# The row sums of y behind the output projection instead of in front of it

## The diff under test

In stage C of TensorE's program the projection now comes first, and both sums behind it. Nothing is changed on the other engines.

```diff
                 t.wait_ge(v_y, 2 * (r + 1))
+                if r == 0:
+                    t.wait_ge(v_wo, 20)
+                for hf in range(2):
+                    b = ring((*st, hf))
+                    for j in range(8):
+                        mm = t.matmul(p_ring[b][:], s_y[w % 2][:, TILE * j:TILE * (j + 1)],
+                                      s_wo[:, D * j + 512 * hf:D * j + 512 * (hf + 1)],
+                                      start=(j == 0), stop=(j == 7))
+                    mm.then_inc(pe_o, 1)
+                    busy[b] = (v_o, 2 * r + hf + 1)
                 if r >= 8:
                     t.wait_ge(v_ys, r - 7)
                 c0 = 2 * (r % 8)
...
                     mm = t.matmul(p_m[:, c0 + 1:c0 + 2], s_sq[:, TILE * j:TILE * (j + 1)], c_one,
                                   start=(j == 0), stop=(j == 7))
                 mm.then_inc(pe_ys, 1)
-                if r == 0:
-                    t.wait_ge(v_wo, 20)
-                for hf in range(2):
-                    b = ring((*st, hf))
-                    for j in range(8):
-                        mm = t.matmul(p_ring[b][:], s_y[w % 2][:, TILE * j:TILE * (j + 1)],
-                                      s_wo[:, D * j + 512 * hf:D * j + 512 * (hf + 1)],
-                                      start=(j == 0), stop=(j == 7))
-                    mm.then_inc(pe_o, 1)
-                    busy[b] = (v_o, 2 * r + hf + 1)
```

## The computation

```python
def _layernorm(y, gamma, beta):
    mu = jnp.mean(y, axis=-1, keepdims=True)
    var = jnp.mean(jnp.square(y - mu), axis=-1, keepdims=True)
    return (y - mu) * jax.lax.rsqrt(var + LN_EPS) * gamma + beta

# layer 0: gated linear attention, x is (1, 16384, 1024), 16 heads of 64
q, k, v = x @ Wq.T, x @ Wk.T, x @ Wv.T          # split into heads
a = sigmoid(x @ Wg.T)
def step(h, inp):
    h = a_t[..., None] * h + k_t[..., None] * v_t[..., None, :]
    y_t = jnp.einsum('bhd,bhde->bhe', q_t, h)
y = _layernorm(scan(step), gamma, beta)
attn = y @ Wo.T

x = x + attn(_layernorm(x))
x = x + ffn(_layernorm(x))      # (silu(x Wgate) * (x Wup)) Wdown, hidden 3072
```

## Baseline

| | |
|---|---|
| time, median of 3 (lowest to highest) | 952.65 us (952.27 to 955.19) |
| profiled execution | 953.36 us, span of its slowest core 951.8 us |
| TensorE busy | 870.5 us (91%) |
| VectorE busy | 342.4 us (36%) |
| ScalarE busy | 264.3 us (28%) |
| GpSimd busy | 123.2 us (13%) |
| granted TensorE clock, by core | 0.986 to 0.991 |

### Its profile

The page is one execution under the profiler, slowest core; times in us unless marked ns, Lnnn a source line. Parts: engine busy times, 40 slices in busy tenths (PEclk is TensorE's granted clock), DMA queues, the critical chain, the costliest instruction groups (busy, mean ns, idle before and its releaser), DMA issues.

```text
span 951.8 us, 16643 instructions; the slowest of 8 cores (946.2 to 951.8 us)
## 1 busy us (share of the span) xinstructions
PE 870.5 (91%) x6235; PEld 421.9 (44%) x6336; DVE 342.4 (36%) x603; ACT 264.3 (28%) x483; POOL 123.2 (13%) x118
## 2 busy tenths in 40 slices
PE   0688669999999999989999999999999999999998
PEld 0345224454455445544444444444444444444443
DVE  3514663376557636546622221122222211111111
ACT  1362114833663472245641111111111110000000
POOL 3000010031111112233112111111110000000000
PEclk9999879999999999999999999999999999999999
DMA  9994412344553424996239666465524002223222
GB/s 226 165 168 72 111 33 46 92 110 101 110 106 120 90 56 104 155 157 120 68 90 141 80 78 78 59 74 61 62 23 45 1 1 87 91 91 112 107 89 89
DMA packets 117390, 87.31 MB, mean 92 GB/s; under 512 B 96064, under 2 KB 98368, under 8 KB 117312
## 3 DMA queue, kind: packets, MB, share of 16 engines
q0 software_dynamic: 59712, 29.60, 25.5%
q1 hardware_dynamic: 57600, 56.63, 23.2%
HBM read 85.40 MB, written 19.40 MB: 110 GB/s over the span
## 4 chain that ended last, share of the span: by engine, by line
PE 79%; DMA 6%; issue 5%; DVE 4%; ACT 4%; POOL 1%; ACTq 0%; DVEq 0%; SPq 0%; POOLq 0%
PE p_r L530 31%; PE p_r L542 17%; PE p_r L418 11%; PE p_r L405 6%; PE p_r L383 5%; PE p_r L514 4%; DMA s_wgu<-wui 3%; DMA s_wg<-wgT 2%; ACT s_e L768 1%; DVE s_wo L650 1%; PE p_b L455 1%; ACT s_q L813 1%; PE p_r L435 1%; PE p_s L470 1%; ACT s_k L817 1%
## 5 line engine op out<-in xcount | busy, mean ns | idle before, releaser
L530 PE MATMUL p_r<-s_x2T,s_wgu 128*128 128x512 bf16 x1497 | 330.6, 379 | 9.3 <-DMA s_wgu<-wui 5.8
L530 PEld LDWEIGHTS p_r<-s_x2T,s_wgu 128*128 128x128 bf16 x1536 | 149.4, 98 | 186.7 <-issue 7.8
L542 PE MATMUL p_r<-s_wd,s_hff 128*128 128x512 bf16 x752 | 165.1, 379 | 2.0 <-DVE s_hff L723 1.1
L723 DVE SCALAR_TENSOR_TENSOR s_hff<-p_r,s_act 128x512 bf16<-128x512 f32 x96 | 66.4, 692 | 249.9 <-PE p_r L530 239.6
L844 ACT ACTIVATE s_act<-p_r 128x512 f32<-128x512 f32 x96 | 57.2, 597 | 246.4 <-PE p_r L530 246.3
L542 PEld LDWEIGHTS p_r<-s_wd,s_hff 128*128 128x128 bf16 x768 | 75.1, 98 | 92.0 <-issue 1.6
L383 PE MATMUL p_r<-s_wg,s_xT 128*128 128x512 bf16 x279 | 69.3, 398 | 25.8 <-DMA s_wg<-wgT 14.0
L981 POOL TENSOR_TENSOR s_xr<-s_xr,s_bw 128x1024 f32<-128x1024 f32 x16 | 34.0, 2125 | 348.8 <-DMA s_xr<-xs 332.3
L731 DVE TENSOR_TENSOR s_x<-p_r,s_x 128x512 f32<-128x512 f32 x32 | 22.1, 692 | 144.9 <-PE p_r L542 144.9
L405 PE MATMUL p_r<-s_wv,s_xT 128*128 128x512 bf16 x280 | 65.5, 391 | 7.5 <-DVE s_wo L650 4.9
L418 PE MATMUL p_r<-s_xT,s_wk 128*128 128x512 bf16 (+1 forms) x312 | 63.0, 357 | 1.4 <-issue 1.1
(11 more groups left out here) (81 smaller groups left out, 688.7 us busy)
## 6 DMA issues: line engine op xcount, KB each, us to landing
s_xr<-xs SPq DMA_DIRECT2D x18, 512.0 KB, 6.5
x2d<-s_xr SPq DMA_DIRECT2D x16, 512.0 KB, 4.8
s_x<-x2d SPq DMA_DIRECT2D x16, 512.0 KB, 3.2
out<-s_x SPq DMA_DIRECT2D x16, 512.0 KB, 2.6
s_x<-xs SPq DMA_DIRECT2D x14, 512.0 KB, 5.5
s_wgu<-wgi POOLq DMA_DIRECT2D x24, 256.0 KB, 6.9
s_wgu<-wui POOLq DMA_DIRECT2D x24, 256.0 KB, 7.9
s_wd<-wdi POOLq DMA_DIRECT2D x8, 768.0 KB, 11.2
```

What stands on the lines that cost most here:

```text
L530: mm = t.matmul(p_ring[b][:], s_wgu[hc % 4][:, at_w + TILE * j:at_w + TILE * (j + 1)], s_x2T[:, 2048 * j + 512 * t4:2048 * j + 512 * (t4 + ...
L542: mm = t.matmul(p_ring[b][:], s_hff[hc][:, TILE * ts:TILE * (ts + 1)], s_wd[:, D * hc + 512 * hf:D * hc + 512 * (hf + 1)], start=(hc == 0) ...
L723: v.scalar_tensor_tensor(s_hff[hc][:, 512 * t4:512 * (t4 + 1)], p_ring[bank[(*st, 0)]][:], SCL * SCL, s_act[i % 2][:], ALU.mult, ALU.mult) ...
```

## Measured

Run time went up by 2.4%.

The changed kernel takes 976.3 us (median of 4, 972.65 to 978.77) against 953.19 us before: 1.0236 times as long, interval 1.02 to 1.0273, about 23 us.

What follows compares the result with a forecast made beforehand. TensorE was taken to bound the stretch where the change acts. Terms 5 + 10 + 8 - 1.3 gave about 22 us, some absorbed by later waits for weights, so 18 us more: 970.5 us, range 961 to 979.

Steps and rivals of the forecast that it cites:

- 8 plain rounds: Tiles behind the projection: one free bank, one tile of 1.78 us, then about 0.6 us standing still each, 5 us.
- rounds with short decay-sum tiles behind the projection: Some four rounds where short tiles already wait for the drain: they cover little, about 2.5 us each, 10 us.
- last four rounds: ScalarE loads a table of 1.28 us inside the chain: about 1.9 us each, 8 us.
- wait for the squares gone: TensorE's wait for the squares at the sums goes away: 1.3 us saved in total.
- the cover: Short decay-sum tiles behind the sums cover little of the chain, so about 2.5 us each.
- The existing wait of 1.0 us for this drain: Before the change, short decay-sum tiles already wait for the projection's drain, four times, 1.0 us in all.
- Absorption by later waits: Later waits for weights absorb some of about 22 us, leaving a forecast of 18 us more.
- The strongest way to the other side: Tiles behind each projection mostly find their bank free: only 1.3 us gain remains, about 951.5 us; within 0.3%: chance 0.04.

## Afterwards

### Why the forecast was right in direction and size, and where its terms were off

The forecast was 970.5 us, slower, with 961 to 979 as its range; measured were 976.3 us. The main cause is the one it named. Two of the three PSUM banks through which all tiles go are held by the projection until VectorE has drained them, the drain needs the scale of the rows, and the scale is worked out from the sums. With the sums in front, this chain ran under the projection's 3.6 us. With the sums behind, only one tile of 1.89 us covers it. TensorE waited 20.6 us for the drain on the slowest core, 1.1 us before. Two runs show that the loss hangs on this wait, to within some 3 us by their intervals: with the sums between the two halves of the projection the kernel took 1.0005 times the time of before, and with the order left as changed but the drain freed from the scale, 1.0008 times.

The growth, round by round on the slowest core (from the first weight load of one stage C to that of the next in the two traces; that core's whole span grew by 26.7 us, the slowest against the slowest by 22.8 us):

| part | forecast | measured |
|---|---|---|
| start-up, before the first round | none | 1.1 us |
| 8 plain rounds | 5 us | 7.9 us |
| rounds with short decay-sum tiles behind the projection | 4 of 2.5 us: 10 us | 3, together 1.0 us |
| last plain round, with the wait for feed-forward weights | absorbs a part | 4.3 us |
| last four rounds | 8 us | 12.4 us |
| wait for the squares gone | -1.3 us | at most 0.5 us on this core |

1. *Plain rounds: right, a little small.* One tile of cover, then a wait for the first bank: 0.6 us forecast. The traces have 0.73 to 0.94 us, and the rounds grew by 1.0 us on average (7.9 / 8). The chain has about the length that was read from the trace before: scale ready 1.34 to 1.56 us behind the sums, the drain 0.24 us later.

2. *Rounds with short decay-sum tiles behind: the term that failed.* 10 us were put down, 1.0 us came. The step that failed was the cover: the forecast let the short tiles stand right behind the sums, where "they cover little". In all three of these rounds a gate tile of 1.89 us (line 383) stands between, as long a cover as in a plain round; the two short tiles then wait 0.67 to 0.73 and 0.28 us, about 1.0 us a round and not 2.5. There are also three such rounds and not four: the four waits of before were two each in two rounds. And in those two rounds the chain was late already, so that of the 3.0 us that TensorE now waits in the three rounds, 1.1 us were there before. One of the two in the trace before (core 2):

```profile
255.16 0.34 PE L506 MATMUL p_m<-s_c,s_sq 128*128 128x1 bf16 x8
...
258.09 1.24 ACT L754 ACTIVATE s_xn<-s_x,s_st 128x1024 bf16<-128x1024 f32 x1
...
258.81 1.89 PE L383 MATMUL p_r<-s_wg,s_xT 128*128 128x512 bf16 x8
259.24 0.28 ACT L786 ACTIVATE s_st<-s_st,s_eps 128x1 f32<-128x1 f32 x1
...
260.05 1.41 DVE L706 SCALAR_TENSOR_TENSOR s_xr<-p_r,s_st,s_xr 128x512 f32<-128x512 f32 x2 [3.03 <-ACT s_st L789]
...
260.95 0.38 PE L394 MATMUL p_r<-s_c,s_S 128*128 128x128 bf16 x4 [0.25 <-DVE s_xr L706]
```

The sums are done at 255.50, but ScalarE works off other steps of its program first and reaches line 786 only at 259.24. The drain starts 4.55 us behind the sums, not 1.5 us. After the change, the same round on the same core:

```profile
259.07 0.34 PE L516 MATMUL p_m<-s_c,s_sq 128*128 128x1 bf16 x8
...
259.27 1.89 PE L383 MATMUL p_r<-s_wg,s_xT 128*128 128x512 bf16 x8
...
260.17 0.29 ACT L786 ACTIVATE s_st<-s_st,s_eps 128x1 f32<-128x1 f32 x1 [0.40 <-DVE s_st L698]
...
261.00 1.41 DVE L706 SCALAR_TENSOR_TENSOR s_xr<-p_r,s_st,s_xr 128x512 f32<-128x512 f32 x2 [0.92 <-ACT s_st L789]
...
261.89 0.38 PE L394 MATMUL p_r<-s_c,s_S 128*128 128x128 bf16 x4 [0.73 <-DVE s_xr L706]
...
262.55 0.38 PE L394 MATMUL p_r<-s_c,s_S 128*128 128x128 bf16 x4 [0.28 <-DVE s_xr L706]
```

The sums come 3.9 us later, ScalarE is free by then, and the drain starts 1.59 us behind them: 0.95 us later on the clock of the trace, in a round whose first product starts 0.46 us later. The first short tile's wait grows from 0.25 to 0.73 us; the second's stays at 0.28. The existing wait of 1.0 us for this drain, which the forecast read as a sign that the cost would be added in full, was the sign that the chain was open there already.

3. *The last four rounds: too small.* 1.9 us each were forecast, from a table load of 1.28 us in the chain. The waits were 2.74, 3.34, 2.46 and 2.03 us, 10.6 us together; after the longest TensorE ran for 3.5 us at 1.2 GHz, which cost about 1.5 us more. The table load is as forecast: with a square in place of the silu in the early feed-forward tiles, which leaves ScalarE no table to load, cores 0 to 3 had a median span of 962.1 us instead of 966.9 us. On top came line 698, VectorE's second step of the scale, stretched from 0.22 to as much as 1.17 us on this core beside a GpSimd operation; with one of its operands taken from PSUM it took 0.22 us in every round, and the four waits came to 8.5 us on every core instead of 9.0 to 10.9 us, though that one run shows no gain in time. With these four rounds alone back in the old order, the same cores came to 957.5 us: 9.4 us of the loss lie in them.

4. *Absorption by later waits: on the slowest core the other way.* Some 4 us were taken off for it. On that core the wait for the feed-forward weights grew, from 1.5 to 3.5 us by 510 us of the span, and a stretch at 1.2 GHz followed it, about 1.7 us more. On core 2, the slowest before, the 5.8 us of these waits fell to nothing, so there the forecast's absorption is seen; over all eight cores and the whole span they fell from 17.3 to 13.0 us. The other cores gained or lost up to 4.4 us in the round that ends with this wait; that, the clock and the start-up (up to 2.4 us either way) are among what makes the cores differ by 9 us where they differed by 5.6 us. Core by core the span grew by 14.2 to 26.7 us, though all of them wait 18.8 to 20.7 us for the drain. What decides the landing of those weights on each core was not tried.

So the mechanism was right, and that the sum came near was luck: on the slowest core term 2 was 9 us too large while terms 1 and 3 were 7 us too small, and nothing was absorbed. The strongest way to the other side, that most tiles find their bank free, would have needed a chain shorter than one tile behind the sums; it is 1.34 us, 0.24 us to the start of the drain and 0.75 us for it, 2.3 us together, against 1.89 us.

### What to carry to other kernels

Work that another engine needs before it can give back a buffer belongs in front of the work that fills the buffer, or in its middle: count what runs between the start of that chain and the moment when the buffer is wanted again. Here it was 3.6 us plus a tile in front, one tile behind, for a chain of 2.3 us (3.6 us with a table load). And look in every kind of round which tile really comes next and how long the chain is there: a long tile in between covers it, and where its engine works off other steps first, it may be open already, and starting it later then costs less.

### What the runs showed of the hardware

A VectorE operation on 128 x 1 numbers with both tensor operands in SBUF stood still until a GpSimd operation beside it ended: 0.22 us alone, up to 1.17 us on core 7, ending 0.02 us behind GpSimd's 128 x 1024 addition. In the kernel before it did so too, 1.59 us in one round of core 2, but under the projection, and TensorE had no wait for the drain in that round. With one operand in PSUM it took 0.22 us beside the same addition. VectorE's other operations in these stages with one operand in PSUM (line 706, 0.75 us) showed no stretching either. The Trainium skill, in "SBUF — State Buffer", section "Who interferes with whom", says that a VectorE instruction with two SBUF inputs contends with a GpSimd instruction that reads SBUF, and that one with at most one SBUF input, outside the 2-port performance modes, does not; these traces agree, with 1.17 us for the one and 0.22 us for the other.

On core 7 the granted clock fell to 1.2 GHz twice between 420 and 500 us, right behind waits of 2.12 us (for weights) and 3.34 us (for a bank); before the change it stayed at 2.4 GHz there. The tiles of eight products behind them took 3.55 and 3.36 us, as against 1.89 us at full speed, 1.7 and 1.5 us more. So the second wait, on a bank, cost more than its length. Not every such wait did: over all eight cores the clock fell 13 times in that stretch (5 times before, between 414 and 438 us), but on cores 3 and 6 never, with waits of up to 3.2 and 3.7 us.
